# Feed-forward constants in tiles of their own, x of the feed-forward loaded into freed tiles, and two turns of h placed ahead of a context's turn

### What does this kernel compute?

```python
def _rmsnorm(x, alpha, gamma):
    x = x * jax.lax.rsqrt(jnp.mean(x * x, axis=-1, keepdims=True) + EPS)
    return alpha * x + gamma
...
scores = jnp.einsum('bhqd,bhkd->bhqk', q, k) * scaling
scores = scores + attn_bias[:, None, :, :]
attn = jax.nn.softmax(scores, axis=-1)
ctx = jnp.einsum('bhij,bhjd->bhid', attn, v)
ctx = ctx.transpose(0, 2, 1, 3).reshape(b, n, d)
attn_out = ctx @ wo + bo
x = _rmsnorm(x + attn_out, alpha1, gamma1)
ff = jax.nn.silu(x @ w1 + b1) @ w2 + b2
x = _rmsnorm(x + ff, alpha2, gamma2)
return x
...
x = _layernorm(x + _L0_gnn_ref(x, adj, ...), axis=-1)
```

### What was edited?

b2, alpha2 and gamma2 get tiles of their own, b2_b, alpha2_b and gamma2_b. Their three loads are issued at step 33, once the last context is done. The x of the last normalisation goes for batch 0 into ctx_rows (issued at step 39, once the contexts are turned) and for batch 1 into x_res (issued once the attention's residual has been added). In SPREAD, two turns of h, T(0,0) and T(1,0), stand ahead of the context's turn N(2,1) at step 29; the banks are dealt out in that order. The whole diff:

```diff
--- before.py
+++ after.py
@@ -91,7 +91,7 @@
           ("C", 0, 1): (15,), ("V", 3, 1): (15, 15, 15), ("Q", 2, 1): (17, 17, 17), ("N", 3, 0): (17,), ("C", 1, 1): (18,),
           ("S", 0, 1): (19,), ("G", 2, 0): (19,), ("W", 0, 0): (21, 21, 21), ("N", 0, 1): (21,), ("W", 1, 0): (22, 22, 22),
           ("C", 2, 1): (23,), ("W", 2, 0): (23, 23, 23), ("W", 3, 0): (25, 25, 25), ("N", 1, 1): (25,), ("C", 3, 1): (26,),
-          ("G", 0, 1): (27,), ("N", 2, 1): (29,), ("T", 0, 0): (29,), ("T", 1, 0): (29,), ("T", 2, 0): (31,), ("G", 1, 1): (31,),
+          ("G", 0, 1): (27,), ("T", 0, 0): (29,), ("T", 1, 0): (29,), ("N", 2, 1): (29,), ("T", 2, 0): (31,), ("G", 1, 1): (31,),
           ("N", 3, 1): (33,), ("G", 2, 1): (37,)}
 FILLS = list(SPREAD)
 QK_COUNT = {work: n + 1 for n, work in enumerate(work for work in FILLS if work[0] in "KQ")}
@@ -179,6 +179,8 @@
         w2h, w2l = [sb(name, [P, FC, D], F32R) for name in ("w2h", "w2l")]
         act_f = sb("act_f", [P, 2, N])
         acth, actl = sb("acth", [P, FC, N], F32R), sb("actl", [P, FC, N], F32R)
+        b2_b, alpha2_b, gamma2_b = sb("b2_b", [P, D]), sb("alpha2_b", [P, D]), sb("gamma2_b", [P, D])
+        x_ff = [ctx_rows, x_res]
 
 
         with ExitStack() as projections:
@@ -224,7 +226,7 @@
         mean_ready, rstd_ready, scaled, h_ready = sem("mean_ready"), sem("rstd_ready"), sem("scaled"), sem("h_ready")
         pool_h_ready = sem("pool_h_ready")
 
-        ff_consts_loaded, b1_loaded, b2_loaded = sem("ff_consts_loaded"), sem("b1_loaded"), sem("b2_loaded")
+        ff_consts_loaded, b1_loaded = sem("ff_consts_loaded"), sem("b1_loaded")
         raw_loaded = [sem(f"raw_loaded{i}") for i in range(RAW)]
         w_hi, pool_w_lo, dve_w_lo = sem("w_hi"), sem("pool_w_lo"), sem("dve_w_lo")
         ff_x_loaded = sem("ff_x_loaded")
@@ -444,21 +446,19 @@
                     if s == STEP_OF[last] + 1:
                         sp.wait_ge(scores_read, 2 * (AT_UNIT[last] + 1))
                         load_adj_k(1, i)
-                if s == FF_FIRST + 10:
-                    sp.wait_ge(res_biased, QT * B)
-                    sp.dma_start(bias_b[:], b2.rearrange("(o n) -> o n", o=1).broadcast_to([P, D])).then_inc(b2_loaded, 16)
+                if s == FF_FIRST + 1:
+                    sp.wait_ge(ctx_done, KC * PAIRS * B)
+                    for dst, src in ((b2_b, b2), (alpha2_b, alpha2), (gamma2_b, gamma2)):
+                        sp.dma_start(dst[:], src.rearrange("(o n) -> o n", o=1).broadcast_to([P, D])).then_inc(ff_consts_loaded, 16)
+                if s == STEP["G", DC - 1, B - 1] + 2:
+                    sp.wait_ge(gather_done, DC * B)
+                    sp.dma_start(x_ff[0][:], rows(x, 0)).then_inc(ff_x_loaded, 16)
 
             sp.wait_ge(res_ready, QT * B)
-            sp.wait_ge(res_biased, QT * B)
-            sp.dma_start(x_res[:], rows(x, 0)).then_inc(ff_x_loaded, 16)
-            wait_h(sp, B - 1, QT - 1)
-            for dst, src in ((alpha_b, alpha2), (gamma_b, gamma2)):
-                sp.dma_start(dst[:], src.rearrange("(o n) -> o n", o=1).broadcast_to([P, D])).then_inc(ff_consts_loaded, 16)
+            sp.wait_ge(ff_x_loaded, 16)
+            sp.dma_start(x_ff[1][:], rows(x, 1)).then_inc(ff_x_loaded, 16)
             for b in range(B):
                 for tt in range(QT):
-                    if b == 1 and tt == 0:
-                        sp.wait_ge(y_ready, QT)
-                        sp.dma_start(x_res[:], rows(x, 1)).then_inc(ff_x_loaded, 16)
                     sp.wait_ge(out_ready, QT * b + tt + 1)
                     sp.dma_start(rows(out, b)[:, tt, :], h_rows[:, b, tt, :]).then_inc(out_stored, 16)
             sp.wait_ge(out_stored, 16 * QT * B)
@@ -490,7 +490,7 @@
 
             def bias_h(b, tt):
                 pool.wait_ge(hT_done, DC * (b + 1))
-                pool.tensor_tensor(h_rows[:, b, tt, :], h_rows[:, b, tt, :], bias_b[:], ALU.add).then_inc(h_biased, 1)
+                pool.tensor_tensor(h_rows[:, b, tt, :], h_rows[:, b, tt, :], b2_b[:], ALU.add).then_inc(h_biased, 1)
 
             def bias_x(b):
                 pool.wait_ge(consts_loaded, 16 * 3)
@@ -543,7 +543,7 @@
 
             def gamma_x(b, tt):
                 pool.wait_ge(ff_x_loaded, 16 * (b + 1))
-                pool.tensor_tensor(x_res[:, tt, :], x_res[:, tt, :], gamma_b[:], ALU.add).then_inc(x_biased, 1)
+                pool.tensor_tensor(x_ff[b][:, tt, :], x_ff[b][:, tt, :], gamma2_b[:], ALU.add).then_inc(x_biased, 1)
 
             def rms_ff(n, tt):
                 pool.wait_ge(ff_squared, n + 1)
@@ -557,10 +557,9 @@
                 pool.wait_ge(var_ready, n + 1)
                 pool.tensor_tensor(rstd2[:, tt:tt + 1], var_eps[:, tt:tt + 1], minus_half[:], ALU.pow).then_inc(rstd2_ready, 1)
 
-            pool.wait_ge(b2_loaded, 16)
+            pool.wait_ge(ff_consts_loaded, 48)
             for tt in range(QT):
                 bias_h(0, tt)
-            pool.wait_ge(ff_consts_loaded, 32)
             for tt in range(QT):
                 gamma_x(0, tt)
                 rms_ff(tt, tt)
@@ -863,7 +862,7 @@
             def scale_ff(b, tt):
                 n, row, weighted = QT * b + tt, h_rows[:, b, tt, :], ctx_raw[:, tt % 2, 0:D]
                 dve.wait_ge(sum_ready, n + 1)
-                dve.tensor_tensor(weighted, row, alpha_b[:], ALU.mult).then_inc(ff_scaled, 1)
+                dve.tensor_tensor(weighted, row, alpha2_b[:], ALU.mult).then_inc(ff_scaled, 1)
                 if b == B - 1:
 
                     dve.wait_ge(root_ready, 2 * tt + 1)
@@ -871,7 +870,7 @@
                 dve.wait_ge(ff_rstd_ready, n + 1)
                 dve.wait_ge(ff_scaled, n + 1)
                 dve.wait_ge(x_biased, n + 1)
-                dve.scalar_tensor_tensor(row, weighted, rstd[:, tt:tt + 1], x_res[:, tt, :], ALU.mult, ALU.add).then_inc(y_ready, 1)
+                dve.scalar_tensor_tensor(row, weighted, rstd[:, tt:tt + 1], x_ff[b][:, tt, :], ALU.mult, ALU.add).then_inc(y_ready, 1)
                 dve.wait_ge(y_ready, n + 1)
                 dve.bn_stats(stats[:, tt, :], row).then_inc(stats_ready, 1)
                 dve.wait_ge(stats_ready, n + 1)
@@ -900,7 +899,7 @@
             scale_h(1, QT - 1)
 
             add_ff(0, 0)
-            dve.wait_ge(ff_consts_loaded, 32)
+            dve.wait_ge(ff_consts_loaded, 48)
             scale_ff(0, 0)
             normalise_out(0, 0)
             add_ff(0, 1)
```

### Where does the old version spend its time?

How to read it: one execution, slowest core, us unless ns; L and a number is a source line. 1 busy time by engine, 2 the same in 40 slices (tenths; PEclk the granted TensorE clock), 3 DMA queues, 4 the chain that set the end, 5 groups by cost and what they waited for, 6 DMA issues and landing times. The chain is left out here.

```text
span 254.2 us, 3696 instructions; the slowest of 8 cores (251.2 to 254.2 us)
## 1 busy us (share of the span) xinstructions
PE 242.8 (96%) x1293; PEld 180.6 (71%) x1293; DVE 186.9 (74%) x410; ACT 122.4 (48%) x235; POOL 74.0 (29%) x95
## 2 busy tenths in 40 slices
PE   8899999999999999999999999999979999999990
PEld 8567755665555664676445888899979878899990
DVE  4498688768968989979982988868256678517554
ACT  4544497456284657578687537531111134331111
POOL 3000374601010126246613610027543330066000
PEclk9999999999999999999999999999999999999997
DMA  6999400241232474201005225513200005000100
GB/s 131 292 325 246 99 10 4 17 133 28 89 96 61 109 139 132 56 22 60 0 4 143 101 75 144 147 43 117 71 20 28 30 19 155 0 3 11 51 31 31
DMA packets 14274, 20.79 MB, mean 82 GB/s; under 512 B 1454, under 2 KB 10160, under 8 KB 14256
## 3 DMA queue, kind: packets, MB, share of 16 engines
q1 hardware_dynamic: 13628, 18.39, 26.1%
q0 software_dynamic: 624, 2.17, 4.0%
q10 hardware_dynamic: 4, 0.00, 0.0%
HBM read 17.38 MB, written 1.57 MB: 75 GB/s over the span
## 5 line engine op out<-in xcount | busy, mean ns | idle before, releaser
L669 ACT ACTIVATE probs<-probs 128x512 f32<-128x512 f32 x64 | 38.6, 630 | 27.4 <-DVE probs L817 27.1
L807 DVE CUSTOM_DVE_ANT_0 score_ps<-score_ps,adj_q 128x512 f32<-128x512 f32 x64 | 43.0, 713 | 10.9 <-PE score_ps L1051 10.6
L817 DVE TENSOR_TENSOR probs<-score_ps,adj_k 128x512 f32<-128x512 f32 x64 | 41.1, 683 | 1.2 <-PE score_ps L1051 1.2
L1065 PE MATMUL ctx_ps<-probs,values 128*64 128x512 f32 x128 | 31.1, 606 | 0.0
L1051 PE MATMUL score_ps<-q_parts,k_parts 49*128 49x512 f32 x192 | 28.9, 406 | 0.5 <-DVE probs L817 0.4
L480 POOL TENSOR_TENSOR values<-values,gamma_b 128x384 f32<-128x384 f32 x8 | 8.2, 1019 | 69.2 <-ACT values L635 69.2
L1051 PEld LDWEIGHTS score_ps<-q_parts,k_parts 49*128 49x128 f32 x192 | 16.8, 185 | 6.9 <-DVE probs L817 3.8
L1119 PE MATMUL fill_ps<-w2h,acth 128*128 128x384 f32 x60 | 20.1, 335 | 0.0
L1119 PE MATMUL fill_ps<-w2h,actl 128*128 128x384 f32 x60 | 20.1, 334 | 0.0
L1119 PE MATMUL fill_ps<-w2l,acth 128*128 128x384 f32 x60 | 20.0, 334 | 0.0
L956 PE MATMUL score_ps<-xTh,w1h 128*128 128x512 f32 x48 | 19.1, 399 | 0.4 <-ACT act_f L691 0.4
(11 more groups left out here) (171 smaller groups left out, 537.0 us busy)
## 6 DMA issues: line engine op xcount, KB each, us to landing
raw_ff<-in_L_gnn_w_dram SPq DMA_DIRECT2D x12, 384.0 KB, 3.5
adj_q<-in_adj_dram SPq DMA_DIRECT2D x8, 256.0 KB, 5.6
adj_k<-in_adjT_dram SPq DMA_DIRECT2D x8, 256.0 KB, 8.1
x_in<-in_xT_dram SPq DMA_DIRECT2D x6, 256.0 KB, 10.0
x_res<-in_x_dram POOLq DMA_DIRECT2D x2, 768.0 KB, 6.4
x_res<-in_x_dram SPq DMA_DIRECT2D x2, 768.0 KB, 5.5
out_dram<-h_rows SPq DMA_DIRECT2D x8, 192.0 KB, 1.9
k_parts<-k_parts SPq DMA_DIRECT2D x10, 60.0 KB
```

Source lines behind the costliest of these rows:

```text
L669: act.activation(probs[:, slot, h, :], probs[:, slot, h, :], ACT.Exp).then_inc(exp_done, 1)
L807: dve.tensor_tensor_reduce(out=score_ps[u % 2][h][:], in0=score_ps[u % 2][h][:], in1=adj_q[:, i, :], scale=-1.0, scalar=BIG, op0=ALU.add, ...
L817: dve.tensor_tensor(probs[:, x_no % PROB_SLOTS, h, :], score_ps[u % 2][h][:], adj_k[:, i, :], ALU.add)\
L1065: last = pe.matmul(ctx_ps[HALF * h:HALF * (h + 1), :], values[:, b, kc, HEADS[pair][h], :], probs[:, x_no % PROB_SLOTS, h, :], start=(kc = ...
```

### What were the times without the change?

| what | value |
|---|---|
| time, median of 3 runs | 255.7 us (255.25 to 256.3) |
| the profiled execution's own time | 255.96 us |
| its span, slowest core | 254.2 us (cores: 251.2 to 254.2) |
| TensorE busy | 242.8 us, 96% of the span |
| VectorE busy | 186.9 us, 74% |
| ScalarE busy | 122.4 us, 48% |
| GpSimd busy | 74.0 us, 29% |
| granted TensorE clock, cores' means | 0.991 to 0.997 of full |
| DMA | 20.79 MB, mean 82 GB/s |

### What did the forecast say?

TensorE was taken to bound the kernel from the last attention steps on, without a gap but for three waits. Savings of 0.5 + 1.5 + 0.4 = 2.4 us led to a forecast of 253.5 us, range 252.5 to 255.2.

### Did it help?

Change in run time: -0.57%.

The changed kernel took 254.74 us (median of 17 runs) beside 256.07 us for the kernel before (17 runs): a ratio of 0.9943, 95% interval 0.9926 to 0.996, so 1.5 us faster. Measured once more, beside 15 other runs of the kernel before (median again 256.07 us), it took 253.68 us: a ratio of 0.9903, interval 0.987 to 0.9937, 2.5 us faster. The ratios leave out executions far above a kernel's fastest: of the changed kernel 271.4 us, in which two cores had a lower clock, and 257.87 us in the first set and 256.99 us in the second, in which the clock was as usual and one core ended 4 to 5 us behind the middle of the eight.

What follows compares the result with a forecast made beforehand.

Steps and rivals of the forecast that it cites:

- two of its waits: TensorE in the second batch's feed-forward: 1.53 us for h's split and 0.36 us for the first silu both come off.
- the swap: At step 29, two turns go first: 0.5 of TensorE's 0.63 us wait for the copied context comes off, about 0.15 stays.
- The size of the head start: VectorE's scaled sum, after GpSimd's bias and gamma adds: starts near 182.5 in place of 185.86, 3.3 us earlier.
- The delay from x among the last weight pieces: VectorE's last weight split and residual: about 1 us later, inside 3.0 us of room before TensorE turns h.
- way to a slower kernel: x holds the last weight pieces back 5.5 us; TensorE waits 2.5 us for h, total 257.4 us; slower had chance 0.05.

### Why was the prediction right, and where it missed?

**Main cause: TensorE no longer waits behind VectorE in the feed-forward of the second batch.** Before the change these waits cost the slowest core 1.9 us; after it there are none on any core. The forecast said that the kernel is bound by TensorE, and that two of its waits (1.53 us for the split of the second batch's h, 0.36 us for the first silu) come from VectorE's 4.30 us wait for gamma2, loaded only after the tiles were free. That held. With the order of the turns alone, six of eight cores still waited 0.5 to 2.3 us for the split, the gain was 0.8 us (ratio 0.9967, 0.9939 to 0.9994) and the middle core (the median of the eight) went from 253.9 to 252.9 us. With the swap and early loads in three other placements, the constants, x or both behind the last weight piece, no core waited for the split, the ratios were 0.9889 to 0.9924 on the same chip and the middle core stood at 251.3 to 251.7 us. So the early loads carried more than the swap, 1.2 to 1.6 us of the middle core beside 1.0 us; the forecast had 1.9 of 2.4 us for them, on the slowest core. No run had the early loads without the swap, and none the constants early without x, so their shares are differences between runs.

**The size of the head start.** The forecast put VectorE's scaled sum, which needs GpSimd's results, at 182.5 us in place of 185.86, bound by GpSimd's bias and gamma adds. It measured 182.62, with VectorE waiting 2.78 us for GpSimd. Two terms were off and cancelled: the gamma add took 1.01 us and not 1.39, and the small powers behind it 0.9 us where about 0.5 was left for them. The hit to 0.1 us is partly luck. The next add moved from 189.32 to 186.08, ahead of TensorE's need.

**The swap.** With two turns of h ahead of the context's turn, the forecast took 0.5 of the 0.63 us that TensorE had waited for the copied context, leaving 0.15 because the last gamma add of h ends at 128.77. In the trace the turns follow the scores without a listed gap. The swap alone gave 0.8 us with an interval of 0.2 to 1.6 us, so 0.5 is inside; the middle core gained 1.0 us.

**The delay from x among the last weight pieces.** The forecast allowed about 1 us for it, inside the 3.0 us of room before TensorE turns h, so that no wait comes of it. That held in kind and was sized somewhat low. The cores have to be taken together here, because they differ by 3 us among themselves. With x among the last pieces the middle core rounded the last piece at 166.0 us and started its first feed-forward add at 178.25; with constants and x both behind the weights, on the same chip, at 164.7 and 176.4. That is 1.3 to 1.9 us. Still no core waited for h. With x loaded twice, the last piece came another 2.8 us later, six cores waited 0.4 to 1.0 us for h and seven 0.8 to 1.2 us for its split, and the kernel took 257.85 us, slower than before by a ratio of 1.0073. The forecast's way to a slower kernel named these waits and 257.4 us, for x once; it took one more load of 768 KB to get there, with a shorter wait for h than its 2.5 us, and on two cores there was a stall of 1.3 to 1.5 us of the kind described next.

**A way to lose that the forecast did not name.** It looked at x among the last pieces and not at the loads of b2, alpha2 and gamma2 (broadcasts: each spreads one row of 1.5 KB over 128 partitions), which stand ahead of the first piece of w2, the second weight matrix, in the same queue. In the changed kernel's execution of 257.87 us they landed 5.0, 7.8 and 10.9 us after issue on the slowest core, where six others had 3.7 to 6.0 us; the piece issued behind them took 8.5 us where those had 3 to 4. ScalarE takes the piece before its next silu, so TensorE ran out of free PSUM banks. That core's rows, ScalarE and then TensorE:

```profile
147.17 0.69 ACT L690 ACTIVATE act_f<-score_ps,b1c 128x512 f32<-128x512 f32 x1 [0.61 <-PE score_ps L955]
155.76 0.84 ACT L588 ACTIVATE w2h<-raw_ff 128x768 fp32r<-128x768 f32 x1 [7.90 <-DMA raw_ff<-in_L_gnn_w_dram]
156.51 0.67 ACT L690 ACTIVATE act_f<-fill_ps,b1c 128x512 f32<-128x512 f32 x1
```

```profile
157.32 0.47 PE L955 MATMUL fill_ps<-xTh,w1h 128*128 128x512 f32 x1 [3.59 <-ACT act_f L690]
```

A second core stalled by 1.3 us. Over all profiles with the three broadcasts ahead of that piece, 6 of 32 cores stalled so, by 0.2 to 3.6 us; with the broadcasts behind the weights, none of 24; with the broadcasts doubled, all eight, by 2.6 to 6.7 us. That the piece waits behind the broadcasts agrees with the Trainium skill, "DMA: Bandwidth & Descriptors", section "Queues, rings and completion order": on each engine the descriptors of one queue are consumed in the order of its ring.

**The total.** The forecast was 253.5 us and 2.4 us of gain. The forecast added up the waits of the slowest core. Taken off core by core, the 0.6 to 2.5 us of waits that went bring the eight spans of the profile before from 251.2 to 254.2 us down to 250.6 to 251.8 us, and the second set's profile has 250.7 to 251.6 us. The two measurements gave 1.5 us (254.74 us) and 2.5 us (253.68 us), so the first fell 0.9 us short of the forecast. The middle core is the same in both: the median over the counted runs is 250.95 and 251.15 us, beside 252.7 us for the kernel before in the second set. What differs is the slowest core, 252.8 us in the median of the first and 251.6 us in that of the second. It stays open what delays that one core in the first set. The broadcasts can do it, as the stall above shows, but with them moved behind the weights one core was still up to 3.4 us behind the middle in some runs, and on one chip the changed kernel and the one with both loads moved took 253.68 and 253.3 us, ratios of 0.9903 and 0.9897 that cannot be told apart. A second source lies before 120 us, in every kernel here: TensorE's waits for the rounding of x and of the first weights differ from core to core, by up to 1.8 us. In the profile with the constants behind the weights the slowest core (251.7 us) is the one with the longest of them, 1.8 us; with both loads moved, on the first chip, the slowest (252.0 us) is again the one with the most, 1.8 us in two waits. Whether they make the stragglers of 2 to 3 us is not shown, because no profile of the changed kernel has such a core except that of the broadcasts' stall.

### What carries over to other kernels?

When a tile serves two stages, look at what the second load waits for: here 4.30 us of VectorE's waiting for 192 KB cost TensorE 1.9 us on the slowest core, a few operations further on, and tiles of their own took it away. How early the load goes matters less than that it is in time; put in front of pieces that an in-order engine takes between its other tasks, it spends their room, and one load more (768 KB) turned a gain of 1% into a loss of 0.7%. Where the slowest of eight cores is the metric, take the removed waits off each core for itself, compare middle cores as well as the slowest, and expect the next straggler to set part of the result.

### What did the runs show of the hardware?

- A stall of TensorE can cost more than its length. After the 3.59 us wait of the changed kernel's stalled core the granted clock was 0.54 from 158 to 160 us and 0.61 from 160 to 162 us, near the lower of its two levels (1.2 of 2.4 GHz), and 1.00 from 162 us on. Its span less all listed waits of TensorE was 250.6 us, that of the other seven cores 248.7 to 249.2 us. After a wait of 1.33 us on the core beside it, and after one of 2.6 us with the constants doubled, the clock stayed at 1.00.
- With the constants doubled, the clock of the core shown was 0.50 at the restart and 0.81 from 168 us to the end, between its two levels, with matmuls of 384 columns every 0.20 us where the changed kernel has one every 0.17 us. All eight cores were at 0.81 from 172 us on, also the one that had not slowed down after its 2.6 us. Its span of 272.6 us is 21 us above the 251.6 us of the changed kernel, 6.23 us of it the wait. The Trainium skill, "TensorE: Matmul & The Clock Gate", section "Seeing it yourself", tells of a peak-current limiter that takes a whole die to 13/16 of the clock (81.2%) under dense matmuls. The trace agrees with that level. It does not bear out that dense matmuls on all cores always bring it on: the other kernels ran them on eight cores at means of 0.98 to 1.00 in nearly all executions. Nor was it always the whole die: in one execution of the changed kernel two cores had a mean of 0.885 and ended at 269.5 us, the other two of their die 0.99 and 250.7 us.
- What brings the 0.81 on is not shown. All four executions with the constants doubled had cores at means of 0.90 to 0.93, which points to the common stall; but the kernel before took 282.99 and 284.81 us in two of 15 executions on the same chip, with cores of one die at 0.81 to 0.93, so it comes without a doubled load too.
- Of three broadcasts of 192 KB issued together, while the other seven cores issue theirs, the last took 5.3 to 6.0 us to land on six cores, 8.9 us on one and 10.9 us on one, whose DMA engines were 92% busy at 96 GB/s (150 to 154 us).
